# Expert weights and context keys in another host layout, their splitting on GpSimd, token statistics in smaller groups

**Trace summary.** How to read it: one execution, slowest core, us unless ns; L and a number is a source line. 1 busy time by engine, 2 the same in 40 slices (tenths; PEclk the granted TensorE clock), 3 DMA queues, 4 the chain that set the end, 5 groups by cost and what they waited for, 6 DMA issues and landing times.

```text
span 259.0 us, 6609 instructions
## 1 busy us (share of the span) xinstructions
PE 234.5 (91%) x2416; PEld 212.2 (82%) x2416; DVE 186.0 (72%) x482; ACT 140.5 (54%) x475; POOL 97.2 (38%) x146
## 2 busy tenths in 40 slices
PE   7749999999979989899987899899999899999991
PEld 7738879998868878788776789799889799999981
DVE  2376965879867696657795399874899658777863
ACT  3455685867755368466359332555543564544450
POOL 2463994353731336222155101451234222442432
PEclk9995999999999999999999999999999999999999
DMA  5990022279574003303004203051000000000000
GB/s 133 302 281 16 5 70 81 54 169 253 130 196 150 0 3 94 96 1 87 13 2 129 57 4 96 4 146 42 3 0 2 25 3 1 3 20 3 1 20 20
DMA packets 25271, 17.60 MB, mean 68 GB/s; under 512 B 4302, under 2 KB 24280, under 8 KB 24664
## 3 DMA queue, kind: packets, MB, share of 16 engines
q1 hardware_dynamic: 23480, 16.66, 24.4%
q10 hardware_dynamic: 1760, 0.53, 1.0%
HBM read 11.69 MB, written 5.25 MB: 65 GB/s over the span
## 4 chain that ended last, share of the span: by engine, by line
PE 58%; DMA 13%; DVE 11%; POOL 7%; issue 4%; SPq 3%; ACT 2%; POOLq 0%; DVEq 0%; ACTq 0%
PE bank L1273 11%; PE bank L1032 8%; PE bank L1033 8%; PE bank L1034 8%; PE bank L1038 7%; DMA QP<-MXT 4%; PE bank L1076 4%; DMA X<-in_x 4%; PE bank L1115 4%; DMA q_rows<-QT 4%; PE bank L1254 3%; POOL EX L528 2%; PE bank L1102 2%; PE bank L1237 2%; DMA QP<-q_rows 2%
## 5 line engine op out<-in xcount | busy, mean ns | idle before, releaser
L668 ACT ACTIVATE EX<-bank,NMX 128x128 f32<-128x128 f32 x128 | 45.6, 368 | 34.9 <-DVE NMX L846 34.6
L528 POOL TENSOR_TENSOR EX<-EX,RCP 128x512 f32<-128x512 f32 x32 | 33.4, 1044 | 57.3 <-DVE RCP L956 56.9
L648 ACT ACTIVATE SG<-bank 128x512 f32<-128x512 f32 x32 | 19.1, 597 | 39.1 <-PE bank L1034 39.0
L1273 PE MATMUL bank<-WD,HT 128*128 128x128 f32 x256 | 35.1, 280 | 2.0 <-DVE MR L919 1.0
L1273 PEld LDWEIGHTS bank<-WD,HT 128*128 128x128 f32 x256 | 31.2, 191 | 3.6 <-DVE HT L900 2.5
L907 DVE COPY PTs<-bank 128x512 f32<-128x512 f32 x32 | 22.1, 689 | 16.6 <-PE bank L1038 16.4
L880 DVE SCALAR_TENSOR_TENSOR SG<-SG,bank 128x512 f32<-128x512 f32 x32 | 21.9, 683 | 16.5 <-ACT SG L648 16.4
L537 POOL TENSOR_TENSOR Z<-WY,Z 128x256 f32<-128x256 f32 x27 | 19.7, 728 | 32.6 <-ACT WY L661 32.6
L839 DVE TENSOR_REDUCE NMX<-bank 128x4 f32<-128x512 f32 x32 | 21.8, 682 | 9.9 <-PE bank L1163 9.9
L668 ACT ACTIVATION_READ_ACCUMULATOR EX<-bank,NMX 128x1 f32 x128 | 26.4, 206 | 0.0
L698 ACT ACTIVATE E<-bank 128x512 f32<-128x512 f32 x32 | 17.6, 595 | 15.1 <-PE bank L1237 15.1
(11 more groups left out here) (163 smaller groups left out, 612.6 us busy)
## 6 DMA issues: line engine op xcount, KB each, us to landing
k_rows<-KT SPq DMA_DIRECT2D x12, 192.0 KB, 3.9
KP<-k_rows SPq DMA_DIRECT2D x4, 576.0 KB
q_rows<-QT SPq DMA_DIRECT2D x12, 192.0 KB, 2.4
QP<-q_rows SPq DMA_DIRECT2D x4, 576.0 KB
GUD<-in_L_ffn_gate_w SPq DMA_DIRECT2D x4, 256.0 KB, 5.1
GUD<-in_L_ffn_up_w SPq DMA_DIRECT2D x4, 256.0 KB, 7.0
GUD<-in_L_ffn_down_w SPq DMA_DIRECT2D x4, 256.0 KB, 5.7
WV<-in_L_attn_Wv SPq DMA_DIRECT2D x1, 512.0 KB, 8.1
```

The lines of the kernel that those rows point to most:

```text
L528: g.tensor_tensor(e, e, RCP[:, n % 4, :, None].broadcast_to([P, HU, P]), ALU.mult).then_inc(s["p_norm"], 1)
L668: ins = a.activation(EX[:, n % 3, j * P:(j + 1) * P], bank[S_BANK[n % 3]][:, j * P:(j + 1) * P], ACT.Exp, bias=NMX[:, n % 4, j:j + 1], acc ...
L1273: ins = mm(to[:, h2 * D:(h2 + 1) * D], HT[:, f % 2, i, h2 * P:(h2 + 1) * P], WD[:, e, i, :], start=i == 0, stop=i == 1)
```

**Old kernel.**

| what | value |
| --- | --- |
| median of 3 runs | 260.05 us (258.44 to 264.14) |
| the profiled execution, its own time | 261.07 us |
| its span, first to last instruction | 259.0 us |
| mean granted TensorE clock | 0.985 |
| busy: PE, DVE, ACT, POOL | 234.5, 186.0, 140.5, 97.2 us |
| HBM read and written | 11.69 and 5.25 MB |

**Computes.**

```python
def _L0_attn_ref(latents, ln_gamma, ln_beta, Wq, Wk, Wv, Wo):      # 16 heads of 64
    x = (latents - mu) * rsqrt(var + 1e-05) * ln_gamma + ln_beta
    q, k, v = heads(x @ Wq), heads(x @ Wk), heads(x @ Wv)
    weights = softmax(q @ k.T / sqrt(64));  return (weights @ v) @ Wo
def _L0_xattn_ref(memory, query, b, seq_len):                      # 16 heads of 8
    k_mem, v_mem = jnp.split(memory, 2, axis=2)
    logits = einsum('bhqd,bhkd->bhqk', Q, Kh) + b + MASK_VALUE * (1 - valid)
    return softmax(logits) @ Vh
def _L0_ffn_ref(hidden, router_w, gate_w, up_w, down_w):           # 8 experts, top 2
    for e in range(E):
        y = silu(flat @ gate_w[e].T) * (flat @ up_w[e].T) @ down_w[e].T
        out = out + w_e[:, None] * y
x = layernorm(x + attn(x));  x = layernorm(x + xattn(ctx, x));  x = layernorm(x + ffn(x))
```

**Modification.** Five things are done:

1. The host lays out the context keys as `[D, NTOK]`, the context values and the router with their axes moved, and gate, up and down weights with the contracted axis first. The kernel loads them with plain DMAs: `CKT` instead of `CK`, 1 MB each into `RAWG` and `RAWU` (which are the places of the low parts `WL`), and 1 MB straight into `WD`. The factor 0.5 of the down weights goes into the router's weights.
2. The 12 `w` pieces and 4 `kt` pieces of TensorE are gone, with ScalarE's copies of `KT` and `WD` and SP's waits for buffers.
3. ScalarE's high parts of gate and up now stand in steps 12, 14, to 26, behind the exponentials; the low parts are made by GpSimd, at the end of steps 13, 15, to 27. Context keys are split in four GpSimd instructions in steps 4, 7, 10, 13.
4. Token statistics come group by group: group 1 in step 0 behind the first maxima, groups 2 and 3 in step 4. `XHAT` is made in steps 1, 7 and 10; group 1's is turned in step 3.
5. The mask and bias rows on GpSimd move from steps 2 and 3 to steps 5 and 6.

```diff
-W_STEP = lambda w: 9 + w if w < 8 else 21 + w
+W_STEP = lambda w: 12 + 2 * w
-SETUP = {2: [("xt", 1)], 8: [("xt", 2)], 14: [("xt", 3)]}
+NORM_STEP = (None, 1, 7, 10)
+SETUP = {3: [("xt", 1)], 8: [("xt", 2)], 14: [("xt", 3)]}
 def early_items(n):
-    out = SETUP.get(n, []) + [("kt", g) for g in range(NG) if KT_STEP(g) == n]
-    return out + [("w", i) for i in range(NW) if W_STEP(i) == n]
+    return SETUP.get(n, [])
@@ SP
-            sp.dma_start(CK[:, :, :], ctx_in[:, :, 0:D].rearrange("b s d -> s b d")).then_inc(s["ck_in"], 16)
+            sp.dma_start(CKT[:, :], ctx_keys).then_inc(s["ck_in"], 16)
...
+            for i, of in enumerate((gate_w, up_w)):
+                sp.dma_start(RAW[i][:, :, :], of).then_inc(raw_in[i], 16)
...
-                for w in range(RAW, NW):
-                    if W_STEP(w - RAW) + 1 == n:
-
-                        sp.wait_ge(s["w_full"], w - RAW + 1)
-                        weights_in(w)
+                if n == 4:
+                    for done, count in (("wql_done", 1), ("wkl_done", 1), ("wqk_low", 4)):
+                        sp.wait_ge(s[done], count)
+                    sp.dma_start(WD[:, :, :, :], down_w).then_inc(s["wd_in"], 16)
@@ GpSimd
-                    token_rstd(1, slice(GB, B))
+                    token_rstd(1, slice(GB, 2 * GB))
...
+                if n == 5:
+                    token_rstd(2, slice(2 * GB, B))
...
-                        pool.wait_ge(s["kr_done"], grp + 1)
-                        kt = KT[:, grp % 2, :, :]
+                        if grp >= 2:
+                            pool.wait_ge(k_out[grp - 2], 16 * PARTS)
+                        kt, keys = KT[:, grp % 2, :, :], CKT[:, grp * GP:(grp + 1) * GP]
+                        link(g.tensor_copy(kt[:, 0, :], keys))
+                        link(g.tensor_tensor(KR[:, :], keys, kt[:, 0, :], ALU.subtract))
                         link(g.tensor_copy(kt[:, 1, :], KR[:, :]))
...
-                if n == 2:
+                for w in range(NW):
+                    if W_STEP(w) + 1 == n:
+                        pool.wait_ge(s["wh_done"], w + 1)
+                        es = slice(2 * (w % 4), 2 * (w % 4) + 2)
+                        g.tensor_tensor(WL[w // 4][:, es, :], RAW[w // 4][:, es, :], WH[w // 4][:, es, :].bitcast(F32),
+                                        ALU.subtract).then_inc(s["wl_done"], 1)
+                if n == 5:
                     mask_parts_out()
-                if n == 3:
+                if n == 6:
                     bias_parts()
@@ ScalarE
+                for w in range(NW):
+                    if W_STEP(w) == n:
+                        act.wait_ge(raw_in[w // 4], 16)
+                        if w == 4:
+                            act.wait_ge(s["wvl_done"], 2)
+                        es = slice(2 * (w % 4), 2 * (w % 4) + 2)
+                        a.activation(WH[w // 4][:, es, :], RAW[w // 4][:, es, :], ACT.Copy).then_inc(s["wh_done"], 1)
@@ VectorE
-            token_stats(1, range(GB, B))
...
+                if n == 0:
+                    token_stats(1, range(GB, 2 * GB))
...
-                    link(v.tensor_scalar(row(4), row(2), 1.0, None, ALU.add))
+                    link(v.tensor_scalar(row(4), row(2), 1.0, 2.0, ALU.add, ALU.mult))
...
-                    if grp == n:
+                    if NORM_STEP[grp] == n:
                         token_norm(grp)
...
+                if n == 4:
+                    token_stats(2, range(2 * GB, B))
```

More of the change, by code:

```diff
@@ L40 @@
 NF = NG * E
-NW = 12
-RAW = 4
+NW = 8
 PT_LAG, PV_LAG = 2, 4
@@ L185, in decoder_layer @@
         X2 = at("X2", 0, [P, B, D])
-        CK = at("CK", 4, [P, B, D])
+        CKT = at("CKT", 4, [D, NTOK])
         X1 = at("X1", 4, [P, B, D])
@@ L206, in decoder_layer @@
         KR = put("KR", [D, GP])
-        CKT = put("CKT", [P, 2, GB, D])
-        GUD = at("GUD", 76, [P, RAW, 4, P])
         WQh = at("WQh", 84, [D, H * DH], F32R)
@@ L313, in decoder_layer @@
         wq_in = [sem(f"wq_in{i}") for i in range(3)]
-        raw_in = [sem(f"raw_in{i}") for i in range(RAW)]
+        raw_in = [sem(f"raw_in{i}") for i in range(2)]
         q_out = [sem(f"q_out{g}") for g in range(NG)]
@@ L395, in queries_in @@
                              q_rows[g].rearrange("i j (d h) q -> (i j d) h q", h=H)).then_inc(q_in[g], 16)
-            for w in range(RAW):
-                weights_in(w)
             def fixed_rows():
@@ L736, in token_stats @@
             def token_stats(i, bs):
-                dve.wait_ge(x_in_sem[i], 16)
+                dve.wait_ge(x_in_sem[min(i, 1)], 16)
                 for b in bs:
@@ L748, in token_norm @@
             def token_norm(grp):
[L750 removed]
+                dve.wait_ge(s["rstd_x"], min(grp, 2) + 1)
                 for b in range(GB * grp, GB * grp + GB):
@@ L1126, in setup @@
                     transposes(to, GB, lambda j: XHAT[:, GB * i + j, :]).then_inc(s["xt_full"], 1)
-                elif kind == "kt":
-                    pe.wait_ge(s["ckt_ready"], i + 1)
-                    transposes(to, GB, lambda j: CKT[:, i % 2, j, :]).then_inc(s["kt_full"], 1)
-                elif kind == "w":
-                    pe.wait_ge(raw_in[i % RAW], 16 * (i // RAW + 1))
-                    transposes(to, 4, lambda j: GUD[:, i % RAW, j, :]).then_inc(s["w_full"], 1)
                 elif kind == "mx":
@@ L1269, in _ @@
                     if f == 0:
-                        pe.wait_ge(s["wd_done"], 4)
+                        pe.wait_ge(s["wd_in"], 16)
                     for h2 in range(GB):
@@ L1276, in _, with laid_out @@
             assert filled[0] == len(order)
-_INS = ["x", "ctx_2048", "itok_Bx1_68_817", "L0_attn_ln_gamma", "L0_attn_ln_beta", "L0_attn_Wq", "L0_attn_Wk",
-        "L0_attn_Wv", "L0_attn_Wo", "L0_xattn_b", "L0_ffn_router_w", "L0_ffn_gate_w", "L0_ffn_up_w", "L0_ffn_down_w"]
+_INS = ["x", "ctx_keys", "ctx_values", "itok_Bx1_68_817", "L0_attn_ln_gamma", "L0_attn_ln_beta", "L0_attn_Wq",
+        "L0_attn_Wk", "L0_attn_Wv", "L0_attn_Wo", "L0_xattn_b", "L0_ffn_router_w", "L0_ffn_gate_w", "L0_ffn_up_w",
+        "L0_ffn_down_w"]
+def laid_out(name, inputs):
+    if name == "ctx_keys":
+        return inputs["ctx_2048"][:, :, 0:D].reshape(B, P, H, XH).transpose(3, 2, 0, 1).reshape(D, NTOK)
+    if name == "ctx_values":
+        return inputs["ctx_2048"][:, :, D:2 * D].transpose(1, 0, 2)
+    a = inputs[name]
+    if name == "L0_ffn_router_w":
+        return a.transpose(1, 0)
+    if name in ("L0_ffn_gate_w", "L0_ffn_up_w"):
+        return a.transpose(2, 0, 1)
+    if name == "L0_ffn_down_w":
+        return a.reshape(E, D, 2, P).transpose(3, 0, 2, 1)
+    return a
 def kernel(**inputs):
@@ L1288 @@
     nc = bacc.Bacc("TRN2", target_bir_lowering=False, num_devices=1)
+    inputs = {name: np.asarray(a) for name, a in inputs.items()}
     arrays, args = {}, []
     for name in _INS:
-        a = np.ascontiguousarray(inputs[name])
+        a = np.ascontiguousarray(laid_out(name, inputs))
         arrays[f"in_{name}"] = a
```

59 lines of the change are left out of this document (8 added, 51 removed).

**Estimate beforehand.** TensorE was taken as the bound, busy 234.5 of 259.0 us with 58% of the chain. Terms 5.4 + 4.9 + 0.6 + 1.4 - 0.8 - 0.5 = 11.0 took 261.07 to 250.1, median-adjusted to 249.0; range 245.0 to 254.5.

**After the run.** New time over old: 0.971, so faster.

The changed kernel took 252.77 us, the median of 4 runs (250.98 to 255.34), against 260.22 for the kernel before (258.44 to 264.14, 4 runs). The ratio is 0.971, with a 95% interval of 0.966 to 0.977: faster. (A few executions of any kernel here fall into a slower state; medians and ranges count all runs, ratios and their intervals leave the slow ones out.) The forecast was 249.0 with a range of 245.0 to 254.5; the median is inside it, 3.8 us above the forecast. The profiled execution of the changed kernel is its fastest run, 250.98 us with a span of 249.2. Against the profiled execution of before, 261.07, that is 10.1 us less, where the sum had 11.0; the medians are only 7.4 us apart. So two things want explaining: 0.9 us by the profiles, and the rest by what the profiled run doesn't show.

The account below looks back on a forecast made before the run.

Parts of the forecast that it names:

- the sum: All predicted gains less losses over the whole kernel: 5.4 + 4.9 + 0.6 + 1.4 - 0.8 - 0.5 = 11.0 us.
- The start, 5.4: Up to step 4: first maxima ahead of the statistics, shorter TensorE waits and the clock staying up gain 5.4 us.
- 3.0 was put on the clock: Part of the start's gain: TensorE's work before step 4 runs at the upper clock, about 3.0 us.
- The turned pieces, 4.9: Twelve `w` pieces of 0.36 us and three `kt` pieces of 0.18 leave TensorE, gaining 4.9 us.
- The rival on which they turn into waits: After step 8, chains through DRAM and VectorE set the pace and removed pieces leave idle time: 253.2 us, chance 0.20.
- The queries of group 0, +1.4: Without `GUD` loads, query write and read are 3.9 us shorter; TensorE's wait falls from 1.7 to 0.3, gaining 1.4.
- The clock, as a rival: The clock still falls at the start, behind the gaps that are left; costs 3.0 us, 252.0, chance 0.13.
- 1.1 that had been taken off: From 250.1 for a profiled execution to 249.0, since the earlier profiled run was 1.0 over its median.
- Steps 29 to 32, -0.8: TensorE waits there for chains through DRAM, so 0.8 us of the turned pieces' 4.9 comes back as waiting.
- GpSimd, 0: GpSimd gets 12.0 us more work, low parts and key splits; `EX` starts late within its slack, costing TensorE 0.
- its effect on VectorE, -0.5: GpSimd's added work makes some VectorE instructions stand still; bounds 0 to 12.0 us, taken as 0.5 lost.
- The third rival: Steps 13 to 27: each GpSimd low part stops VectorE 1.27 us and delays `EX` 1.27; 269 us, chance 0.05.

Follow-up runs that it names:

- the clock alone: The kernel before with 24 matmuls, read by nobody, filling TensorE's wait ahead of its second scores; 256.69 us, 0.991.
- the start alone: The kernel before with only the changed order of token statistics, XHAT and GpSimd's mask and bias rows, weights and keys still turned on TensorE; 256.49 us, 0.992.
- the two runs with the queries first: The changed kernel with GpSimd's QT instructions ahead of EX, 252.04 us (0.970); the same with SP's fixed rows in step 7 instead of 9, 249.09 us (0.962).
- the two variants of the kernel before: The kernel before with only the new order of statistics and mask rows, 256.49 us; and with 24 unread matmuls ahead of the second scores, 256.69 us.
- the repeat: The changed kernel run again with no edit, beside a later group of runs; 253.47 us, 0.979 against the kernel before.
- the run with the backlog cleared: Changed kernel, QT ahead of EX, fixed rows in step 7, statistics of groups 2 and 3 behind step 5's maxima, GpSimd's mask rows in step 3; 249.5 us, 0.965.
- with the queries first and the wait filled: The changed kernel with QT ahead of EX and 24 unread matmuls in TensorE's wait for group 0's queries; 251.24 us, 0.969.

**Why the prediction was right, and which step failed.**

**The start, 5.4: the place is reached as foretold.** Step 4's first product was foretold at 21.5 and came at 21.90, so 5.4 us earlier than 27.26. Of that, 3.0 was put on the clock; the clock alone brought 2.7. What the sum did not have is that a lead in the first steps is not kept whole: with the old statistics 4.8 us are lost in step 3 and 3.0 of them at the end, and the start alone keeps 2.8 by the medians. The 1.9 us go between steps 3 and 5, where the statistics of groups 2 and 3 now stand; the sum has no term for these four sequences. Moving them a step later brought step 5 1.45 us sooner and step 7 nothing, so they are not the whole cause, and the rest stays open. So of the 5.4 about 3.0 was kept. The Trainium skill (TensorE: Matmul & The Clock Gate, HAM oscillation — how this bites in real kernels) has idle gaps between bursts put TensorE to half rate. The runs agree at this place, 0.50 behind the two gaps and 1.00 with the first of them filled; behind the wait at 66 to 69 us one profile agrees (0.51) and another does not (1.00).

**The turned pieces, 4.9: the price of a piece was right.** Twelve of 0.36 us were put at 4.3, less 0.8 in steps 29 to 32, so 3.5; adding them back costs about 3.4 by the profiles and 1.9 to 2.6 by the medians. The first eight cost 2.86 by step 16. The rival on which they turn into waits (0.20), which had 253.2, is out for these eight, though the median of 252.77 lies near its time: a chain through DRAM that starts with work of the same steps moves with that work, so an earlier TensorE does not simply run into it.

**The queries of group 0, +1.4: this step failed.** The prediction took both transfers to be slow for one reason, the `GUD` loads of 256 KB issued among them, and had write and read at 2.5 and 3.3 us without them, so that of the wait of 1.7 "nothing should be left". The read took 5.49 without a single one beside it, and 5.1 to 6.0 in the variants. Those loads were issued into the middle of the reading, but in the trace of before their first bytes moved at 76.3 us, 0.8 us before the read ended. Nor is it the keys of group 3 beside it: the reads of the other groups, with no keys beside them, landed 5.0 to 5.4 us after their issue in both traces. So about 5 us is what this read takes. The proportion from the write's 2.48 to the read had no row behind it. The chain of before, a little further on, had rows that spoke against it:

```profile
103.54 0.33 SPq L394
...
105.11 4.93 DMA QP<-MXT
```

Line 394 issues the read of group 1, with no weights on their way, and rows of 4 KB each issued behind it on the same queue landed only at 110.04; the read itself landed at 108.74, 5.20 us after its issue, where 3.3 would have had it through by 106.8. The write can be held up by the keys' own traffic on SP's queue, as the two runs with the queries first show: 4.21 with it, 2.48 without. That is not all of it: the write took 4.05 with the turned pieces back, when the keys had landed at 61.4, as the last part of the write was issued, and it took 2.72 and 2.77 in the two variants of the kernel before, with every `GUD` load in place, where the kernel before had 4.15. What made the 4.05 and the 4.15 so long stays open; it was not the weight loads alone. So the chain was shortened by 0.98 us only, where 3.9 was foretold. TensorE's lead at the place grew 2.2 us more than the lead of the chain's start, where 1.1 was foretold (68.99 less 2.9 against 77.25 less 1.7 at the wait, 60.12 against 67.41 at the write). So the wait grew to 2.9: a loss of 1.20 us where 1.4 was to be gained, 2.6 in all.

**The clock, as a rival: the mechanism was there, at another place.** "The clock still falls at the start" had 0.13, and at the start it did not fall. But it can fall behind the grown wait at 69 us: of the seven profiles with a wait of 2.5 to 2.9 us there, four show it (those of the repeat, the turned pieces back, the low parts on VectorE and the statistics a step later) and three do not. In the repeat it costs 1.9 us, about what lies between the profiled run and the median (1.8; 2.5 to the repeat's). That the unprofiled runs fell at the same place is inferred from their mean clocks. The prediction asked for the clock from 18 to 28 us and nowhere else. With that wait filled the median is 2.3 us lower. The miss of 3.8 us adds up: 0.9 by the profiles (250.98 against 250.1), of which the failed step alone is 2.6 and everything else together gave 1.7 back; 1.8 from the changed kernel's profiled run to its median; and 1.1 that had been taken off because the profiled run of before lay above its median. That the others gave anything back is partly luck: the start kept 2.4 us less than its 5.4, and what made up for it was not taken apart by a run. A part may be the eight low parts that VectorE no longer makes, which the sum gave no gain of their own.

**Steps 29 to 32, -0.8: about right, by a row that was misread.** Only one of the two waits for `MXT` in the earlier trace rows stands in these steps, the 1.3 at 147 us; the other, 0.9, stands at 110 us, in about step 25. Over the whole kernel the waits for `MXT` fell from 2.2 to 0.8 us, and those for `VT` rose from 1.4 to 1.9. Yet with the pieces back the last four cost 0.8 us instead of 1.4, so 0.6 had been turned into waiting. From step 17 on the lead grows by 1.6 us, more than these 0.8, so something else is gained there too.

**GpSimd, 0, and its effect on VectorE, -0.5.** GpSimd's work rose by 12.6 us, foretold 12.0, with 1.28 us for a low part. `EX` does come late, up to 3 us behind its reciprocal where a backlog of one to two was foretold, and nobody waits for it, as the run with the backlog cleared shows. VectorE's busy time fell by 5.6 us, but the eight low parts (5.5) and the four subtractions `KR` (1.65, 0.41 each) taken from it are 7.1. So about 1.5 us of other work was added or stretched; the groups that grew most are `VE` (1.02 to 1.53 us, with one instruction more) and the normalization `X<-Y` (3.08 to 3.43). Whether any of this stood on the path, as the 0.5 put down for it says, was not measured by itself.

The third rival, by which the low parts hold up the steps from GpSimd, had 269 and is out by the result. With the low parts on VectorE, ahead of the reciprocals, the kernel loses 3 to 5 us: GpSimd makes them in time that nobody misses.

**What to carry to other kernels.**

A wait of TensorE costs its length and, where the clock falls behind it, in these runs another 2 to 3 us: look at the granted clock behind every long wait, in more than one execution, and hold the runs against their mean clock before their spread is called noise. Cost a transfer by a row of the same transfer in another group, never in proportion to a different one, and when a wait is to shrink because TensorE arrives with less behind it, ask first whether the chain it waits for ends earlier by as much. In a queue with several users look at who was issued ahead: here the fixed rows put two steps earlier on SP, and two GpSimd instructions put ahead of a third, together brought 253.47 us (ratio 0.979) down to 249.09 (0.962).

**What the hardware did that I had not expected.**

The same program falls or does not fall to the lower clock behind the same wait: nearly 3 us of standing still, 66 to 69 us, were followed by 1.00 in one profile and by 0.51 in another. Either way the level is 1.00 through the wait itself. And 24 matmuls whose results nobody reads, put into it, keep the level at 1.00 behind it, for a gain of 2.3 us at the queries and of 2.4 us at the start of the kernel before. The mean clock says roughly which runs were hit: the kernel before has run in 256.17 us at a mean clock of 0.995, where it mostly takes 258 to 260 at 0.98. It is no sure sign, since a fall counts the same wherever it lies: with the queries first and the wait filled, 251.13 us was measured at 0.999 and 249.68 at 0.994.

A write of three times 192 KB took from 2.48 to 4.21 us; in the changed kernel, issuing it 1.3 us earlier behind the same keys made it longer by three quarters of what was won, and with the keys through it was back at 2.48. The read of 576 KB back took 5.0 to 6.0 us whatever stood beside it; why it is that slow, and whether another layout of these rows in DRAM would help, was not tried. The Trainium skill (DMA: Bandwidth & Descriptors, Issuing engines are not separate DMA queues) says that DMAs started by different engines run on the same 16 DMA engines and interleave. No run here shows that, since SP issued both the keys and the queries; what the runs show is one issuer's transfers in each other's way, 4.21 us with a DMA share of 0.86 ahead of the write and 2.48 with 0.22.
